# Four quarter-array products for the last convolution tap, for q and k and for the shared product

### What is the reference?

```python
def conv_all(x):                      # x: (4, 64, 56, 56) f32
    x = L0(x)   # 3x3 conv with sign weights, partial sums over 16 terms, each divided by 16,
                # rounded, clipped to [-16, 15]; their sum wrapped to 8 bits, scaled
    x = L1(x)   # spatial self-attention
    x = L2(x)   # depthwise 3x3 + BN + relu, 1x1 + BN + relu, each cut by a threshold
    return L3(x)

def _L1_conv_ref(x, wq, bq, wk, bk, wv, bv, gamma):
    q = jnp.einsum('dc,bcn->bdn', wq, xf) + bq[:, None]      # d = 8, c = 64, n = 3136
    k = jnp.einsum('dc,bcn->bdn', wk, xf) + bk[:, None]
    v = jnp.einsum('oc,bcn->bon', wv, xf) + bv[:, None]
    attn = jax.nn.softmax(jnp.einsum('bdi,bdj->bij', q, k), axis=-1)
    return gamma[0] * jnp.einsum('bij,bci->bcj', attn, v).reshape(B, C, H, W) + x

def _L3_conv_ref(x, ...):             # E = 8 experts, 2 of them chosen for each image
    shared = silu(bn(conv1x1(x, shared_w)))
    for e in range(E):
        h = silu(bn(conv3x3(x, w1[e])))                      # 64 -> 128 channels
        y = bn(conv1x1(h, w2[e]))                            # 128 -> 64
        expert_out = expert_out + gate[e] * y                # gate is 0 for those not chosen
    return shared + expert_out + x
```

### What does the change do?

The ninth tap of two convolutions (the same chunk of the two halves of the image, the same expert) becomes one block of four products of 64 rows x 64 columns, a quarter of the array each: the two row halves serve the two halves of the image, the two column halves the two halves of the 128 hidden channels, and they write two PSUM banks. A pair of convolutions so takes nine blocks in place of ten, and a round 72 in place of 80. The four products of a q or k step, and those of a shared step, likewise take a quarter of the array each instead of a half with zeros. All that was pinned to block numbers moves; the first-layer steps spread over 58 blocks in place of 64; the two convolutions of a pair now interleave, so that their PSUM banks are filled and freed in a new order; w2 follows its pair in the third block of the next pair, in place of the fifth. Weights for the ninth tap and the shared product are laid on both row halves in the setup.

```diff
+ORDER = ((0, 0), (0, 1), (0, 2), (1, 0), (None, 4), (0, 3), (1, 1), (1, 2), (1, 3))
+BPP = len(ORDER)
-BLOCKS = NCONV * NBLK
+BLOCKS = NPAIRS * BPP
+HALF_DONE = (5, BPP - 1)
+SPAN = 58
...
-    Plan(tuple(2 + 2 * k for k in range(2 * KK)), 38, 39, 42, (44, 46), 51, 53, 55, 57, 59),
+    Plan(tuple(1 + 9 * k // 5 for k in range(2 * KK)), 33, 34, 37, (39, 41), 46, 48, 50, 52, 54),
...
     if b < 0:
-        return j * 64 // STEPS
-    return (j - 2) * 64 // (STEPS - 2) if j >= 2 else -1
+        return j * SPAN // STEPS
+    return (j - 2) * SPAN // (STEPS - 2) if j >= 2 else -1
...
-    late = 6 if j % NPAIR == 0 else 5 if j < STEPS - 4 else 4 if j < STEPS - 2 else 3
+    late = 5 if j % NPAIR == 0 else 4 if j < STEPS - 2 else 3
...
-        wqk = sb("wqk", [P, 2, 2, 4, 4, D])
+        wqk = sb("wqk", [P, 2, 4, 4, D])
...
-                    if e >= 0 and m % NBLK == 0 and m > 0:
-                        silu(e, m // NBLK - 1)
+                    if e >= 0 and m % BPP == HALF_DONE[0] + 1:
+                        silu(e, m // BPP * 2)
+                    if e >= 0 and m % BPP == 0 and m > 0:
+                        silu(e, m // BPP * 2 - 1)
...
                 for h in range(2):
-                    lhs = wqk[:, h, w].rearrange("c a b d -> c (a b d)")
+                    rows = slice(C * h, C * h + C)
+                    lhs = wqk[rows, w].rearrange("c a b d -> c (a b d)")
                     for half in range(2):
-                        mm = pe.matmul(out[C * half:C * half + C, h], lhs[:, C * half:C * half + C], x1[:, s, :],
+                        mm = pe.matmul(out[C * half:C * half + C, h], lhs[:, C * half:C * half + C], x1[rows, s, :],
                                        start=True, stop=True)
...
                 for k in range(2):
+                    rows = slice(C * k, C * k + C)
                     for h in range(2):
-                        mm = pe.matmul(out[C * h:C * h + C, k], sh_cut[:],
-                                       taps(x3_h[e // (B - 1)], slice(0, P), PITCH + 1, 2 * i + k + NSUB * h), start=True, stop=True)
+                        mm = pe.matmul(out[C * h:C * h + C, k], sh_cut[rows],
+                                       taps(x3_h[e // (B - 1)], rows, PITCH + 1 - k, 2 * i + k + NSUB * h), start=True, stop=True)
...
-                i, n = divmod(m, NBLK)
-                c, h, ex = conv_at(i)
-                src, at = ((x3_h, 0), (x3_h, PITCH), (x3_h, 2 * PITCH), (x3_v, 2), (x3_v, 2 * PITCH + 2))[n]
-                src = src[e // (B - 1)]
+                k, n = divmod(m, BPP)
+                half, tap = ORDER[n]
                 if m == 0:
                     pe.wait_ge(x3_v_in, 16 * 4 * (e + 1))
-                if n == 0 and (e > 0 or i >= 2):
-                    pe.wait_ge(silu_done, e * NCONV + i - 1)
-                for half in range(2):
-                    to = HID * n + C * half
-                    mm = pe.matmul(acc[C * half:C * half + C, CONV_BANK + i % 2, 0:CH], chosen[:, e % 2, ex, to:to + C],
-                                   taps(src, slice(0, P), at, c + NSUB * h), start=(n == 0), stop=(n == NBLK - 1))
-                if n == NBLK - 1:
+                if tap == 0 and (e > 0 or k > 0):
+                    pe.wait_ge(silu_done, e * NCONV + 2 * k + half - 1)
+                c, ex = divmod(k, 2)
+                img_h, img_v = x3_h[e // (B - 1)], x3_v[e // (B - 1)]
+                if half is None:
+                    for h in range(2):
+                        rows = slice(C * h, C * h + C)
+                        for part in range(2):
+                            to = HID * tap + C * part
+                            mm = pe.matmul(acc[C * part:C * part + C, CONV_BANK + h, 0:CH], chosen[rows, e % 2, ex, to:to + C],
+                                           taps(img_v, rows, (2 - h) * PITCH + 2, c + NSUB * h), start=False, stop=False)
+                    return
+                src, at = ((img_h, 0), (img_h, PITCH), (img_h, 2 * PITCH), (img_v, 2))[tap]
+                for part in range(2):
+                    to = HID * tap + C * part
+                    mm = pe.matmul(acc[C * part:C * part + C, CONV_BANK + half, 0:CH], chosen[:, e % 2, ex, to:to + C],
+                                   taps(src, slice(0, P), at, c + NSUB * half), start=(tap == 0), stop=(tap == 3))
+                if n == HALF_DONE[half]:
                     mm.then_inc(conv_mm, 1)
...
                         conv(e, m)
-                        if m % 10 == 4 and m > 4:
-                            w2(b, e, m // 10 - 1)
+                        if m % BPP == 2 and m > BPP:
+                            w2(b, e, m // BPP - 1)
...
-                    out_of(lambda ps: dve.tensor_copy(table[0:C, e, 4 * HID:5 * HID], ps[0:C, 0:HID]))
+                    out_of(lambda ps: dve.tensor_copy(table[:, e, 4 * HID:5 * HID], ps[:, 0:HID]))
...
-                    if e >= 0 and m % 20 == 5 and m > 5:
-                        total(e, m // 20 - 1)
+                    if e >= 0 and m % (2 * BPP) == 3 and m > 3:
+                        total(e, m // (2 * BPP) - 1)
```

More of the change, by code:

```diff
@@ L98 @@
 PLANS = (
-    Plan(tuple(2 + 2 * k for k in range(2 * KK)), 38, 39, 42, (44, 46), 51, 53, 55, 57, 59),
-    Plan(tuple(2 + 4 * k // 3 for k in range(2 * KK)), 26, 27, 30, (32, 34), 47, 49, 51, 53, 55),
-    Plan(tuple(2 + 4 * k // 3 for k in range(2 * KK)), 26, 27, 30, (32, 34), 47, 49, 51, 53, 55),
-    Plan(tuple(1 + k // 2 for k in range(2 * KK)), 27, 28, 40, (43, 45), 52, 55, 57, 61, 62),
+    Plan(tuple(1 + 9 * k // 5 for k in range(2 * KK)), 33, 34, 37, (39, 41), 46, 48, 50, 52, 54),
+    Plan(tuple(1 + 6 * k // 5 for k in range(2 * KK)), 23, 24, 27, (29, 31), 40, 42, 44, 46, 48),
+    Plan(tuple(1 + 6 * k // 5 for k in range(2 * KK)), 23, 24, 27, (29, 31), 40, 42, 44, 46, 48),
+    Plan(tuple(1 + k // 2 for k in range(2 * KK)), 24, 25, 34, (37, 39), 46, 49, 51, 55, 57),
 )
@@ L278, in build @@
         b2_gated = sb("b2_gated", [P, 2, 2])
-        wv_raw, sh_raw = x1[0:C, 0, 0:2 * C].rearrange("o (h c) -> o h c", h=2), x1[0:C, 1, 0:C]
+        wv_raw = x1[0:C, 0, 0:2 * C].rearrange("o (h c) -> o h c", h=2)
+        sh_raw = x1[0:C, 1, 0:2 * C].rearrange("o (h c) -> o h c", h=2)
         pw_raw = x1[0:C, 2, 0:2 * C].rearrange("o (h c) -> o h c", h=2)
@@ L368, in build @@
             (bv_row[:, C:C + 1], t_in["L1_conv_gamma"].rearrange("(a c) -> a c", a=1)),
-            (sh_raw, t_in["L3_conv_shared_w"].rearrange("o c a b -> o (c a b)")),
             (router_b[:], t_in["L3_conv_router_b"].rearrange("(a e) -> a e", a=1)),
@@ L375, in build @@
                 (wv_raw[:, h, :], t_in["L1_conv_wv"]),
+                (sh_raw[:, h, :], t_in["L3_conv_shared_w"].rearrange("o c a b -> o (c a b)")),
                 (dw_w[C * h:C * h + C, :], t_in["L2_conv_dw_w"].rearrange("c a h w -> c (a h w)")),
@@ L427, in taps @@
             return img[:, r + ROWS * c:r + ROWS * c + ROWS, x:x + W]
-        W1_AT = 28
+        W1_AT = 26
         prep_jobs = 3 + 1 + 1 + 2 + 3 + 1 + 2 * E
@@ L783, in setup @@
                     job(lambda ps: pe.transpose(ps[:, 0:C], pw_raw.rearrange("o h c -> o (h c)"), ident[0:C, 0:C]))
-                    job(lambda ps: pe.transpose(ps[0:C, 0:C], sh_raw, ident[0:C, 0:C]))
+                    job(lambda ps: pe.transpose(ps[:, 0:C], sh_raw.rearrange("o h c -> o (h c)"), ident[0:C, 0:C]))
                 if m == 6:
@@ L796, in setup @@
                           for i, ks in enumerate(TAP_PAIRS) for h, k in enumerate(ks)])
-                    job(lambda ps: pe.matmul(ps[0:C, 0:HID], w1e[:, LAST_TAP], ident[:], start=True, stop=True))
+                    job(*[lambda ps, h=h: pe.matmul(ps[C * h:C * h + C, 0:HID], w1e[:, LAST_TAP], ident[:], start=True, stop=True)
+                          for h in range(2)])
             pe.wait_ge(w0_ready, 1)
@@ L1033, in _ @@
                 conv(e, m)
-                if m % 10 == 4 and m > 4:
-                    w2(B, e, m // 10 - 1)
+                if m % BPP == 2 and m > BPP:
+                    w2(B, e, m // BPP - 1)
             w2(B, e, NPAIRS - 1)
@@ L1075, in _ @@
             dve.memset(xf[C:P, HIN - 1:HIN, :], 0.0).then_inc(edges_zeroed, 1)
-            dve.memset(table[C:P, :, 4 * HID:5 * HID], 0.0)
             dve.memset(wqk[:], 0.0)
@@ L1079, in _ @@
             dve.memset(pw_t[:], 0.0)
-            dve.memset(sh_t[C:P], 0.0)
             dve.memset(part_mask[:], 0.0)
@@ L1134, in setup @@
                             for p in range(3):
-                                last = dve.tensor_copy(wqk[half, h, :, a, p, :], wqk_t[half])
+                                last = dve.tensor_copy(wqk[half, :, a, p, :], wqk_t[half])
                     last.then_inc(bias_ready, 1)
@@ L1148, in setup @@
                              for h in range(2)])
-                    out_of(lambda ps: dve.tensor_copy(sh_t[0:C], ps[0:C, 0:C]))
+                    out_of(lambda ps: dve.tensor_copy(sh_t[:], ps[:, 0:C]))
                 if m == 6:
```

### What did one profiled run look like?

The page is one execution under the profiler, slowest core; times in us unless marked ns, Lnnn a source line. Parts: engine busy times, 40 slices in busy tenths (PEclk is TensorE's granted clock), DMA queues, the critical chain, the costliest instruction groups (busy, mean ns, idle before and its releaser), DMA issues.

```text
span 1160.0 us, 20367 instructions
## 1 busy us (share of the span) xinstructions
PE 1000.2 (86%) x7112; PEld 444.5 (38%) x7112; DVE 800.9 (69%) x1976; ACT 815.6 (70%) x1971; POOL 197.9 (17%) x277
## 2 busy tenths in 40 slices
PE   0677679998776799998888899998888899999998
PEld 0345323333333333345444333345444333344443
DVE  7466569998766699988544699958444699974200
ACT  0564669996776699976765799976765799942311
POOL 0032112225111122250011222210011222210000
PEclk9998879997988699999999899999999899999999
DMA  7993870001539910012420593012420500001400
GB/s 239 293 284 86 318 213 1 2 1 51 140 103 267 334 31 1 2 51 81 121 72 8 123 385 84 2 50 82 121 72 8 122 2 1 1 2 44 100 8 21
DMA packets 86949, 113.96 MB, mean 98 GB/s; under 512 B 7919, under 2 KB 72703, under 8 KB 86847
## 3 DMA queue, kind: packets, MB, share of 16 engines
q1 hardware_dynamic: 84464, 109.79, 33.1%
q10 hardware_dynamic: 2382, 2.88, 0.8%
HBM read 51.10 MB, written 48.11 MB: 86 GB/s over the span
## 4 chain that ended last, share of the span: by engine, by line
PE 31%; ACT 22%; issue 9%; DVE 4%; POOL 0%; DVEq 0%; ACTq 0%; POOLq 0%
ACT probs L673 17%; PE acc L968 16%; PE work L818 3%; PE acc L884 3%; PE work L843 2%; PE acc L984 2%; PE work L873 2%; PE acc L830 1%; ACT rounded L650 1%; ACT factor L678 1%; DVE rounded L1190 1%; PE work L952 1%; PE work L930 1%; DVE probs L1239 1%; ACT probs L657 1%
## 5 line engine op out<-in xcount | busy, mean ns | idle before, releaser
L673 ACT ACTIVATE probs<-work,neg_max 128x448 f32<-128x448 f32 (+1 forms) x700 | 433.5, 643 | 13.2 <-DVE neg_max L1206 13.2
L1206 DVE TENSOR_REDUCE neg_max<-work 128x1 f32<-128x448 f32 (+1 forms) x700 | 392.8, 615 | 13.2 <-PE work L873 13.1
L884 PE MATMUL acc<-probs,rounded 128*64 128x448 f32 (+3 forms) x1600 | 334.6, 500 | 2.4 <-POOL rounded L620 2.1
L650 ACT ACTIVATE rounded<-work 128x784 int16<-128x784 f32 x264 | 210.4, 821 | 114.8 <-PE work L818 109.9
L873 PE MATMUL work<-k,q 96*64 96x448 bf16 x1372 | 249.2, 383 | 25.2 <-POOL k L606 9.8
L1190 DVE TENSOR_SCALAR rounded<-rounded 128x784 bf16<-128x784 int16 x288 | 140.6, 497 | 127.1 <-ACT rounded L650 126.8
L818 PE MATMUL work<-front,w_lhs 96*64 96x392 bf16 x1056 | 152.2, 366 | 55.4 <-DVE probs L1239 18.9
L968 PE MATMUL acc<-x_hv,chosen 128*64 128x392 f32 x960 | 189.9, 499 | 0.0
L873 PEld LDWEIGHTS work<-k,q 96*64 96x64 bf16 x1372 | 78.4, 109 | 289.5 <-ACT probs L673 272.0
L620 POOL TENSOR_TENSOR rounded<-v_bias,v_factor 128x256 f32<-128x256 f32 (+1 forms) x200 | 107.8, 560 | 368.9 <-DVE v_factor L1223 332.5
L673 ACT ACTIVATION_READ_ACCUMULATOR probs<-work,neg_max 128x1 f32 (+1 forms) x700 | 150.9, 216 | 0.0
(11 more groups left out here) (193 smaller groups left out, 747.8 us busy)
## 6 DMA issues: line engine op xcount, KB each, us to landing
front<-im2col SPq DMA_DIRECT2D x288, 152.2 KB, 3.2
im2col<-parts SPq DMA_DIRECT2D x27, 1218.0 KB, 17.7
im2col<-parts SPq DMA_DIRECT2D x18, 609.0 KB, 8.1
x_hv<-x SPq DMA_DIRECT2D x24, 406.0 KB, 8.0
front<-x SPq DMA_DIRECT2D x8, 406.0 KB, 8.5
out<-shared SPq DMA_DIRECT2D x32, 98.0 KB, 2.2
xf<-in_x SPq DMA_DIRECT2D x6, 406.0 KB, 16.1
x_hv<-in_L_conv_w ACTq DMA_DIRECT2D x1, 2304.0 KB, 15.5
```

Source lines behind the costliest of these rows:

```text
L650: act.activation(rounded[:, m % RING], ring_banks(b, "main", m), ACT.Copy).then_inc(round_done, 1)
L673: act.activation(probs[0:rows, odd, u], work[0:rows, energy_bank(t % TURN, u), 0:KEYS], ACT.Exp, bias=neg_max[0:rows, odd, u:u + 1], accum ...
L884: mm = pe.matmul(acc[C * h:C * h + C, s, 0:n], v_scaled[0:rows, odd, u, :], probs[0:rows, odd, u, at:at + n], start=(t == 0), stop=(t == N ...
L1206: dve.tensor_reduce(neg_max[0:rows, t % 2, u:u + 1], work[0:rows, energy_bank(t % TURN, u), 0:KEYS], AX.X, ALU.max, negate=True).then_inc( ...
```

### What were the times without the change?

| | |
|---|---|
| time, median of 3 (lowest to highest) | 1157.66 us (1156.83 to 1158.05) |
| profiled execution: time, span | 1161.72 us, 1160.0 us |
| busy share of the span: PE, DVE, ACT, POOL | 86%, 69%, 70%, 17% |
| mean granted TensorE clock | 0.945 |
| round 0 (first layers of image 1, no experts) | about 262 to 390 us |
| round 1 (experts of image 0) | about 508 to 649 us |
| round 2 (experts of image 1) | about 767 to 910 us |
| round 3 (experts of image 2, no next image) | about 1028 to 1093 us |
| experts of image 3 alone | 1093 to the end |

### Faster or slower?

Faster: a run takes 3.9% less time than it did.

The changed kernel takes 1112.69 us (median of 4, 1110.86 to 1113.33) where the kernel before, on the same chip, takes 1157.24 us: a ratio of 0.9613, 95% interval 0.9596 to 0.9629, or 44.6 us less. The profiled execution of the changed kernel took 1113.33 us, its span is 1111.6 us.

The account below looks back on a forecast made before the run. TensorE was taken to set the time where experts run. Savings of 14.4 us (pairs), 7 less 2 and 3 us (q and k) and 3.6 us (shared), together 26, less 1 us for order, gave 1133 us, range 1115 to 1155.

Parts of the forecast that it names:

- charged 1 us: New positions of silu and w2: ScalarE keeps fewer blocks of slack, a loss of 1 us.
- 26 us for the products: All quarter products: ninth taps of 32 pairs, q and k steps and eight shared steps together save 26 us.
- its term: Ninth tap of 32 pairs of convolutions: 0.45 us left each, 14.4 us in all, all on the path.
- Four quarters stream together: Each pair of convolutions, q or k step and shared step loses one block's time, 0.66 us, before the switch of shape.
- The strongest case against: Row halves don't overlap; each quarter block costs two blocks plus 0.31 us, up to 1180 us; chance of slower 0.09.
- The switch of shape: Array changing shape and back around each quarter block: 0.2 us an excursion, estimated below a 0.31 us bound.
- Forecast 8 us: q and k steps: 5 us in rounds 1 and 2, 3 us ahead of them.
- The 2 us that were to fall into waits: The 16 q and k steps of rounds 1 and 2: of 7 us saved, about 2 fall into existing waits.
- the rounds without experts: The 16 q and k steps before round 1: little gained, as TensorE isn't the limit; perhaps 3 us in all.
- Forecast 3.6 us: Eight shared steps in quarter products save 3.6 us.

### Why the time ended below the range: the order gave 16 us where it was charged 1 us

**The main cause.** The change took 44.6 us, 1157.24 to 1112.69 (ratio 0.9613, 0.9596 to 0.9629), in two parts. The quarter products are worth 29.6 us: with all of them back at half the array, in the new order, the kernel took 1142.3 us. The new order is worth the other 16 us: that kernel, whose products are those of before, is 16.0 us faster than the kernel before (ratio 0.9873, 0.984 to 0.9905). Less the 29.6 us alone, the kernel before would take 1127.6 us, an estimate, which lies inside the range; the order took it out. Forecast were 26 us for the products and a loss of 1 us for the order. That 26 lies near 29.6 is luck: the ninth tap gave less than its term and q and k more than twice theirs.

**What bounds the kernel where experts run.** The prediction held that TensorE does, and that VectorE and ScalarE have slack. That is right for the two stages without a next image: with the ninth tap at half the array there, a stage took 2.8 to 2.9 us more, which is its 8 pairs of convolutions times the 0.36 us that a pair is longer in the last experts. In rounds 1 and 2 it was incomplete. PE was busy 128.07 of 145.96 us in round 1, and the idle 18 us got no term. One piece of 3.42 us in them came from the order of the blocks.

**Four quarters stream together.** Forecast and measured. A float32 product is two matmul records; eight records of 64 x 64 (four products) take 0.82 us, four of 128 x 64 (two products) took 0.66. The strongest case against, that the two records of a float32 product hold up the next tile, didn't occur: the eight weight loads lie within 0.21 us, and two blocks' work is done in one and a quarter. In two steps of four quarter products one behind the other, the groups of four records follow each other in 0.33 us once the first has passed, the pace of half-array records. The Trainium skill, "TensorEngine Tiling (Array Packing)", section "Key Properties", says that different tiles can load weights and multiply in parallel; this trace agrees, with 0.82 us for what took 1.32 us as halves.

**The switch of shape.** The change to another array shape and back was taken as 0.2 us; it is 0.31 us (1.32 - 0.82 = 0.50 us saved in the block, 4.76 - 4.61 = 0.15 us lost behind it, of 0.66 us to be had). The rows before had 0.31 us around one tiny product, and the forecast cut that down without a reason; that 0.31 us held the tiny product itself too, so that the two figures are equal is in part chance. The Trainium skill, "TensorEngine Tiling (Array Packing)", section "Key Properties", says that a change of the tiling mode drains the engine. The trace agrees in so far as each change costs time: 0.43 us from the last full-height records to the first quarter, where 0.33 us is the pace; what the engine does in that time no row shows. So the 32 pairs gave 10.0 us and not 14.4: with the ninth tap alone back at half the array the kernel took 1122.68 us. By the stages of the traces it is 11.5 us, the 32 x 0.36 us of the last experts.

**q and k.** Forecast 8 us, 5 of them in rounds 1 and 2 and 3 ahead of them; they gave 18.2 us (1130.88 us with them alone at half the array), and 16.9 us when put alone into the kernel before (1158.26 to 1141.33). Rounds 1 and 2 lost 4.1 us each and rounds -1 and 0 lost 5.1 and 3.4. With q and k alone in quarters in the kernel before, rounds 1 and 2 lost 4.0 and 5.8 us and rounds -1 and 0 lost 6.7 and 7.1. Two steps failed. The 2 us that were to fall into waits did not: in rounds 1 and 2 the whole 8 x 0.5 us came through. And the rounds without experts were taken as bound elsewhere because PE was busy only 94 of 128 us, and given 3 us; they gave 8.5 by the stages and 10 by the medians. The rows on this: ScalarE waited 16.7 us for the q and k steps of round 0 in the kernel before and 8.6 us in the changed one, and at the granted clock of that round, 0.81 and 0.82, part of the steps ran at 1.2 GHz (records of 0.86 us, against 0.49 at 2.4 GHz), where a step has more to save. That the chain through ScalarE and VectorE is why the shorter steps count there is argued from these rows and not shown by a run.

**The shared product.** Forecast 3.6 us. Its two steps in the last experts went from 2.64 to 1.48 us, 1.16 us a stage, 4.6 us in all if each counts. The stage of the last experts took 66.24 us with all products back at half the array and 65.15 with the ninth tap alone, so 1.1 us there is the shared product's; round 3 gives 0.5 us by the same pair of kernels. The total times leave 1.4 us for it (29.6 less 10.0 less 18.2), a difference of three that are good to about 2 us each; it wasn't run alone, and its size stays between 1.4 and 4.6 us.

**The order.** This is the step that failed and put the time below the range: the prediction charged 1 us for the new positions, as a loss of slack, and the order gave 16 us. In rounds 1 and 2 of the kernel before, VectorE's read of a finished chunk's sum stood right behind the choice of the experts, and both behind a step that ScalarE rounded only after the router's exponential and its table load of 1.28 us; in each of the two rounds PE stood 3.42 us for it, and then ran 6.8 us at 1.2 GHz (twice 3.4 us in round 1). Two separate edits of the kernel before, with all its products, take that order away, each along with other moves. With the first-layer sums, and q, k and v behind them, one block nearer it took 1140.1 us (from 1156.42, ratio 0.9854). With the routing three blocks sooner, and w2 and the sum of the outputs two, it took 1143.34 us (ratio 0.9883); the stages where only w2 and the outputs moved stayed as they were. Rounds 1 and 2 fell by 9.4 and 9.6 us, and by 8.1 and 8.1 us, and PE's clock in round 1 was 1.00 in both where it was 0.98. The changed kernel's choice stands three blocks ahead of the read. Its order with the old products has no such piece either (the longest wait for that read is 1.6 us), and its rounds 1 and 2 are 6.6 and 4.9 us shorter, 11.5 of the 16 us. The forecast had seen the positions move, and judged them by slack in blocks alone, without looking at which wait ended PE's longest idle time.

**What stays open.** With the routing sooner, the 8.1 us of round 1 are 4.5 us less idle time of PE (17.9 to 13.4) and 3.6 us less busy time for the same products (128.07 to 124.44). The 6.8 us at half the clock would make 3.4 us of the latter, an estimate for work that takes twice as long at 1.2 GHz; no run held the clock, so this isn't shown. In the new order with the old products rounds 1 and 2 fell by 6.6 and 4.9 us only, less than by either single edit. In round 1 PE's busy time fell as much there (to 124.60 us), but it still stood idle 14.8 us, so the new positions also cost something. Round 0, which has no experts, was 3.8 us shorter in that kernel; neither single edit shows it (120.1 and 119.8 us against 119.7). PE was busy 80.9 us there in place of 86.3 at a granted clock of 0.85 in place of 0.81; why wasn't tried. The 5.1 us of round -1 are no finding, because that stage differs by 4 us between traces of one program. So 4 to 5 of the 16 us have no cause shown.

### What carries over to other kernels?

Where a product leaves half the rows of the array to zeros, put two of them side by side as row tiles that write different PSUM banks; reckon one product's streaming saved and 0.3 us paid for each change of shape and back, so that lone quarter blocks of 392 float32 columns keep about half the gain, and quarter blocks one behind the other pay it once. Where all engines follow one list of blocks, a change that renumbers the blocks is a second change: list what stands next to what on each engine before and after, and measure the order alone, with the old work in it. Look for the one or two longest idle pieces of the bounding engine, and follow each back through the in-order engine that releases it: here a tiny router step, off the path by its size, held a sum behind it, and parting the two took 8 to 9.6 us out of each of two rounds.

### What did the runs show of the hardware that was not expected?

The two records of a float32 product don't hold up the other quarters of the array: the eight records of four products start as two groups of four. Behind a change of shape the second group starts 0.38 us after the first (at 1060.39 and 1060.77 us) and the next block 0.82 us after it. Where two such steps stand one behind the other, the later groups follow in 0.33 us (1049.62, 1049.94, 1050.27 us), as half-array records do. So quarters stream at full pace, and the extra 0.31 us is the price of changing from 128 x 64 to 64 x 64 and back. A standstill of PE of 3.42 us in a stretch that was otherwise busy was followed, 1.5 us after work came back, by 3.4 us at 1.2 GHz (granted clock 0.50 from 605.0 to 608.4 us, round 1 of the kernel before), so an idle piece may cost more than its length. In round 2 the same piece was followed, 0.5 us after work came back, by 6.8 us at 1.2 GHz. In round 1 of the changed kernel and of the kernels with sooner sums and with sooner routing, all without that piece, the clock was 1.00 throughout; dips of 3.4 us are also found elsewhere, one in round 2 of the changed kernel (from 742.5 to 745.9 us).
